# A graph-attention and expert kernel: every third weight block turned on TensorE, splits three units ahead, edge keys compared in groups of 512

## The chip, the cores and the metric

The kernel runs on one core of one Trainium2 chip. The time is that of the device for one execution, in microseconds (us). A core has TensorE (matrix products, PE in the profile), VectorE (DVE), ScalarE (ACT), GpSimd (POOL) and SyncE (SP), each with an instruction queue of its own; they wait for one another through semaphores only. 16 DMA engines move data between HBM and the on-chip memory SBUF; products are accumulated in PSUM, in eight banks.

## The reference

x is 384 rows of 1024 numbers. Six thousand edges (src, dst, type) give an attention mask. The part that matters here:

```python
mask = jnp.full((N, N), -jnp.inf)                 # N = 384
mask = mask.at[src, dst].set(w[edge_type - 1])    # 6144 edges, some repeated: the last one stands
q = x @ wq.T + bq; k = x @ wk.T + bk; v = x @ wv.T + bv           # "outer" products, 1024 x 1024 each
q2 = (q @ wiq.T + biq); k2 = (k @ wik.T + bik); v2 = (v @ wiv.T + biv)   # "inner" products, 16 heads of 64
scores = einsum('hnd,hmd->hnm', q2, k2) / 8 + mask
out = softmax(scores) @ v2                        # then out @ wo.T + bo, added to x
```

x in this is the layer-normed input. Behind it stand a second layer norm and a layer of four live experts (two of them for each row), which the change doesn't touch.

## The kernel before

**Weights.** Each fp32 weight matrix is cut into eight blocks of 128 rows (128 x 1024). Block u (the kernel counts 24 outer ones, 24 inner ones, then 8 of the output) is loaded into one of six buffers `raw`, multiplied by 64 and split into two fp16 halves, high by ScalarE and low by VectorE (`w_part`, lines 1173 and 1488, into the natural-order buffers `wn`, which the traces call `xn` or, once, `vt_hi`), and then turned by one DMA transpose on SyncE's queue (line 425) into `wbt`, one of three buffers; `w` in the traces. SyncE's queue does, in order and for each block: wait for the split, wait until the product three blocks before is done (its buffer is free), transpose, and load the next block into the same `raw` buffer. Blocks 0 and 1 go another way: TensorE turns them in fp32 into two PSUM banks (`weight_turns`, line 747, eight turns), and ScalarE and VectorE evacuate the halves from there straight into `wbt` (lines 1179 and 1505).

**The outer stage.** 24 units, `it` 0 to 3 with k 0 to 5, two row blocks each of q, k and v per `it`. Unit u is 24 matmuls of 384 columns on TensorE (line 718: eight row chunks, three fp16 products each). ScalarE reads the result as fp16 (line 1204), VectorE as fp32 (`y`, line 1546) and subtracts (line 1552). Two PSUM banks alternate, so unit u waits for the `y` of unit u-2. In their program order ScalarE and VectorE do for unit u: `w_ahead`, that is the split of block u+2; VectorE the comparison groups due; then the result of unit u.

**The mask.** Key = 384 src + dst for each edge, 48 columns of 128 edges. A later edge with the same key in the same column must win. GpSimd spreads the keys of four columns (`keyb`, line 603), TensorE turns them (`key_turns`, line 730, four fp32 turns), so that each partition sees the 128 keys of a column as a row, and VectorE compares: four instructions of 128 columns (line 1561), each with `upper`, the pattern of what is later, and adds up the hits. An edge that has a later twin is written to a spare row behind the mask. There are 12 groups of four columns; `keys_per_unit` puts them at units 1 (two), 2 to 11 (one each). GpSimd then scatters each column, 128 values of 4 bytes, into one of two masks in HBM by an indirect DMA (line 622): columns 0 to 23 into mask 0, the rest into mask 1, each scatter behind the landing of the one before on the same mask, since two columns can hold the same key. At the end both masks are read back (line 632), and VectorE lays the second over the first (line 1687), before the first row of scores.

**The inner phases.** Eight phases of three units (q2, k2, v2 for two heads; lines 718 and 848). The attention of phase r runs inside phase r+1 (`att_step`, lines 804 and 806 scores, 694 turns, 830 product with v). Between them four small copies bring the heads' halves to other partitions (`stack_q`, `stack_k`, lines 638 to 648), issued by GpSimd, behind all of the mask's DMAs in its queue. `w_ahead` runs here too. Then follow the output product (`early`, `out_turn`; blocks 48 to 55), the second norm and the experts.

## Time and profile before

| | |
|---|---|
| median of 3 runs | 557.38 us (556.89 to 558.92) |
| the profiled execution | 555.92 us, its span 554.2 us |
| granted TensorE clock | 0.969 |
| TensorE busy | 496.8 us (90%) |
| VectorE | 381.0 us (69%) |
| ScalarE | 268.5 us (48%) |
| GpSimd | 117.2 us (21%) |
| chain that ended last | PE 39%, DMA 24% (20% of it the mask's scatters), DVE 16%, issue 10%, ACT 7% |

The span runs from the first to the last instruction; all numbers of the trace are us from its start. The chain follows the last instruction back to what released it, step by step. A busy TensorE isn't one at its peak, since matmuls overlap and their durations include that: 24 matmuls of 384 columns are listed with 0.33 us each and take 3.9 us together. The DMA share is that of all 16 engines and can exceed 1 where packets wait for one another.

### The profile page before, as it was taken

The page shows a single profiled execution, that of the slowest core. Times are in us where ns is not written, and L with a number is a line of the kernel's source. Part 1 is how long each engine was busy: PE and PEld are TensorE (multiplying, and loading weights), DVE is VectorE, ACT ScalarE, POOL GpSimd, SP SyncE. Part 2 cuts the span into 40 slices and gives each one's busy share as a digit, 9 for nine tenths or more (in the row PEclk, how much of TensorE's full clock was granted, in tenths as well). Part 3 has the DMA queues.
Part 4 walks back from the last instruction along what each step waited for, and adds up shares of the span by engine and source line. Part 5 has one row for each costly group of instructions (what it writes and reads, how often), then busy time and mean ns, then how long its engine had stood idle before and what let it go on. Part 6 is the DMA issues. An engine that isn't in the chain of part 4 may idle for free.

```text
span 554.2 us, 11741 instructions
## 1 busy us (share of the span) xinstructions
PE 496.8 (90%) x4272; PEld 362.5 (65%) x4272; DVE 381.0 (69%) x855; ACT 268.5 (48%) x457; POOL 117.2 (21%) x152
## 2 busy tenths in 40 slices
PE   5979898898839999999999799797999999999986
PEld 5845554454527767776776456764888887788862
DVE  5797784554426777777767654798876676766777
ACT  3523333333517777776775311233555554554651
POOL 4453454344421100111010000142001010000550
PEclk8889999999969999999999789999999999999998
DMA  8499999999977779777776394619789879878933
GB/s 293 176 234 229 228 208 233 228 223 227 226 199 176 187 176 183 187 182 166 181 183 113 78 217 86 192 48 294 217 229 282 242 207 304 269 205 224 298 147 114
DMA packets 181743, 112.10 MB, mean 202 GB/s; under 512 B 125436, under 2 KB 166596, under 8 KB 181704
## 3 DMA queue, kind: packets, MB, share of 16 engines
q1 hardware_dynamic: 175200, 97.01, 71.2%
q0 software_dynamic: 5280, 11.70, 6.9%
q10 hardware_dynamic: 1224, 2.87, 1.4%
q8 instruction: 24, 0.39, 0.3%
q14 instruction: 15, 0.12, 0.1%
HBM read 74.57 MB, written 7.10 MB: 147 GB/s over the span
## 4 chain that ended last, share of the span: by engine, by line
PE 39%; DMA 24%; DVE 16%; issue 10%; ACT 7%; POOL 1%; ACTq 1%; DVEq 1%; POOLq 0%
DMA edge_mask<-val,place 20%; PE bank L1059 12%; PE bank L718 10%; PE bank L1073 7%; DMA w<-xn 3%; DVE xn L1488 2%; PE bank L830 2%; ACT xn L1173 2%; PE bank L694 2%; DVE w L1727 1%; DMA etw<-_L_gnn_edge_type_weights 1%; DVE pt L1482 1%; ACT w L1307 1%; PE bank L848 1%; ACT y L1254 1%
## 5 line engine op out<-in xcount | busy, mean ns | idle before, releaser
L718 PE MATMUL bank<-xt_hi,w 128*128 128x384 f16 (+1 forms) x416 | 98.7, 317 | 13.6 <-DMA w<-xn 10.5
L1059 PE MATMUL bank<-xn,w 128*128 128x224 f16 x800 | 95.3, 259 | 1.8 <-DVE kt_hi L1941 1.2
L1059 PEld LDWEIGHTS bank<-xn,w 128*128 128x128 f16 x800 | 76.6, 98 | 3.6 <-DVE kt_hi L1941 2.1
L1488 DVE SCALAR_TENSOR_TENSOR xn<-raw,xn 128x1024 f16<-128x1024 f32 x53 | 64.9, 1227 | 10.3 <-ACT xn L1173 10.0
L1307 ACT ACTIVATE w<-raw 128x1024 f16<-128x1024 f32 x45 | 47.1, 1053 | 45.8 <-PE bank L1059 26.1
L1727 DVE SCALAR_TENSOR_TENSOR w<-raw,w 128x1024 f16<-128x1024 f32 x45 | 56.1, 1249 | 17.0 <-ACT w L1307 16.7
L718 PEld LDWEIGHTS bank<-xt_hi,w 128*128 128x128 f16 x416 | 40.0, 99 | 41.7 <-issue 6.9
L622 POOL DMA_INDIRECT edge_mask<-val,place x48 | 50.9, 1061 | 67.1 <-DMA edge_mask<-val,place 60.2
L718 PE MATMUL bank<-xt_lo,w 128*128 128x384 f16 (+1 forms) x208 | 64.8, 317 | 0.0
L1173 ACT ACTIVATE xn<-raw 128x1024 f16<-128x1024 f32 x53 | 55.5, 1051 | 9.5 <-DMA w<-xn 9.5
L1231 ACT ACTIVATE probs<-masked,negmax 128x384 f32<-128x384 f32 x48 | 29.5, 614 | 31.3 <-DVE negmax L1627 29.9
L1059 PE MATMUL bank<-negmask,w 128*128 128x224 f16 x160 | 41.4, 259 | 0.0
L1546 DVE TENSOR_SCALAR y<-bank,bias 128x384 f32<-128x384 f32 x32 | 19.6, 614 | 31.4 <-ACT qt_hi L1204 9.9
L718 PE MATMUL bank<-keyb,w 128*128 128x384 f16 x192 | 37.2, 346 | 2.6 <-DVE keyb L1657 1.3
L718 PE MATMUL bank<-qt_hi,w 128*128 128x384 f16 x128 | 35.9, 336 | 0.9 <-issue 0.9
L848 PE MATMUL bank<-w,vt_hi 128*128 128x128 f16 x384 | 35.2, 219 | 0.5 <-DMA w<-xn 0.5
L718 PE MATMUL bank<-kt_hi,w 128*128 128x384 f16 x128 | 34.8, 326 | 0.3 <-DMA w<-xn 0.3
L848 PE MATMUL bank<-w,vt_lo 128*128 128x128 f16 x192 | 33.6, 219 | 0.0
L848 PEld LDWEIGHTS bank<-w,vt_hi 128*128 128x128 f16 x384 | 29.6, 98 | 1.9 <-DMA w<-xn 0.9
L1226 ACT ACTIVATE pt<-bank 128x384 f16<-128x384 f32 x48 | 23.2, 484 | 14.5 <-PE bank L694 14.3
L718 PEld LDWEIGHTS bank<-keyb,w 128*128 128x128 f16 x192 | 19.2, 103 | 15.1 <-issue 4.1
L1073 PE MATMUL bank<-qt_hi,vt_lo 128*128 128x512 f16 (+1 forms) x80 | 26.6, 395 | 2.4 <-DVE qt_lo L1953 2.4
(263 smaller groups left out, 971.9 us busy)
## 6 DMA issues: line engine op xcount, KB each, us to landing
raw<-in_L_ffn_w SPq DMA_DIRECT2D x62, 512.0 KB, 4.7
raw<-in_L_gnn_wq SPq DMA_DIRECT2D x8, 512.0 KB, 5.0
raw<-in_L_gnn_wk SPq DMA_DIRECT2D x8, 512.0 KB, 4.6
raw<-in_L_gnn_wv SPq DMA_DIRECT2D x8, 512.0 KB, 4.4
raw<-in_L_gnn_wiq SPq DMA_DIRECT2D x8, 512.0 KB, 4.6
raw<-in_L_gnn_wik SPq DMA_DIRECT2D x8, 512.0 KB, 4.3
raw<-in_L_gnn_wiv SPq DMA_DIRECT2D x8, 512.0 KB, 4.3
raw<-in_L_gnn_wo SPq DMA_DIRECT2D x8, 512.0 KB, 4.1
```

The lines of the kernel that those rows point to most:

```text
L622: pool.indirect_dma_start(mask_dram[c], bass.IndirectOffsetOnAxis(ap=place[:, b:b + 1], axis=0), val[:, b:b + 1], None).then_inc(mask_writ ...
L718: mm = pe.matmul(acc, w[wi][:, k, :], act[ai][:, k, :], start=(k == 0 and wi == 0 and ai == 0), stop=(k == KD - 1 and wi == 1))
L848: mm = pe.matmul(acc[:, cols], proj["v"][ai][:, k, cols], wb[2][wi][:, k, :], start=(k == 0 and ai == 0 and wi == 0), stop=(k == KD - 1 an ...
L1059: mm = pe.matmul(bank[which][:, 0:CAP], w[wi][:, k, :], xe[ai][:, k, :], start=(k == 0 and wi == 0 and ai == 0), stop=(k == KD - 1 and wi ...
L1073: mm = pe.matmul(out_bank[2 * st + half][0:rows_, :], ht[j % 2][hi_][:, P * st:P * st + rows_], w[wi][:, 512 * half:512 * (half + 1)], sta ...
L1173: act.activation(nat[:, 0, :], raw[k][:], ACT.Copy, scale=W_SCALE).then_inc(w_hi, 1)
L1226: act.activation(pt[kk % 2][0][:].rearrange("p t c -> p (t c)"), turn_bank(f"P{kk}", first, r, par)[:, 0:N], ACT.Copy).then_inc(t3_hi, 1)
L1231: act.activation(probs[k % 3][:], masked[k % 2][:], ACT.Exp, scale=-1.0, bias=negmax[:, k:k + 1], accum_out=rowsum[:, k:k + 1]).then_inc(p ...
L1307: act.activation(wb[b][0][:].rearrange("p k c -> p (k c)"), raw[slot][:], ACT.Copy, scale=W_SCALE).then_inc(f_hi, 1)
L1488: dve.scalar_tensor_tensor(out=nat[:, 1, :], in0=raw[k][:], scalar=W_SCALE, in1=nat[:, 0, :], op0=ALU.mult, op1=ALU.subtract).then_inc(w_l ...
L1546: dve.tensor_scalar(y, (acc or acc_bank[k % 2])[:, 0:N], scale, b, ALU.mult, ALU.add).then_inc(y_ready, 1)
L1727: dve.scalar_tensor_tensor(out=wb[b][1][:].rearrange("p k c -> p (k c)"), in0=raw[slot][:], scalar=W_SCALE, in1=wb[b][0][:].rearrange("p k ...
```

## The change

**Third blocks.** In the outer stage the blocks with k = 2 and 5 are no longer split in SBUF and turned by DMA: TensorE turns them (eight fp32 turns, at the start of unit u for block u+2, where k is 0 or 3), ScalarE and VectorE evacuate them in two halves each, as blocks 0 and 1 before. That is eight blocks. SyncE skips their transposes.

**Splits three ahead.** `w_ahead` at unit u now treats block u+3 instead of u+2, in the outer and the inner stage; the separate split of block 50 (`w_part(8, 2)`) goes.

**Keys by product.** `keyb` is not filled any more. The edge ends come a second time, as a 96 x 128 tile (`ends_i`, two DMAs on ScalarE's queue), as fp16. One matmul of a column of `ends_mul` (384 and 1 in two rows, broadcast) with it puts the 128 keys of a column on all partitions: four fp16 matmuls a group in place of the four fp32 turns. GpSimd makes `ends_mul` between its second and third rstd. The casts and turns of src and dst go.

**Groups.** Comparison j of a group covers its own column and all later ones of the group: 512, 384, 256 and 128 columns, with `later_than` (`upper` and then ones). Edges repeated anywhere among the 512 of a group are thus found; four rows of spare places, one for each column. A scatter waits only for the group before it on the same mask; its four go out one behind the other, mask 0's group first.

**Order.** ScalarE's softplus of the type weights moves from the front to behind the evacuation of block 2. VectorE's loop over `it` 2 and 3 is written out, ScalarE's runs over 1 and 2.

```diff
@@ SyncE
                 u = 6 * it + k
                 sp.wait_ge(w_lo, u + 1)
-                if u < 2:
+                if on_pe(it, k, it < 4):
                     return
-                if u >= 3:
-                    sp.wait_ge(mm_done, u - 2)
-                src = wn_first if u == 2 else wn[k % 3]
+                sp.wait_ge(mm_done, u - 2)
+                src = wn[k % 3]
@@ helpers
+        def on_pe(it, k, outer):
+            return outer and (k % 3 == 2 or (isinstance(it, int) and it == 0 and k < 2))
@@ GpSimd
-            for t in range(T):
+            link(pool.memset(ends_mul_f[:], 0.0))
+            for t in range(2):
                 rstd_of(t, norm_step, 4 * t + 4)
+            link(pool.affine_select(out=ends_mul_f[:], ..., fill=float(N), base=0, ...))
+            link(pool.affine_select(out=ends_mul_f[:], ..., fill=1.0, base=-NB, ...))
+            pool.tensor_copy(ends_mul[:], ends_mul_f[:]).then_inc(ends_mul_ready, 1)
+            rstd_of(2, norm_step, 12)
...
-            pool.wait_ge(edge_step, 1)
-            for n in group_of:
-                pool.tensor_copy(keyb[:, 4 * n:4 * n + 4, :],
-                                 edge[:, 3, 4 * n:4 * n + 4].unsqueeze(2).to_broadcast([P, 4, P])
-                                 ).then_inc(keyb_ready, 1)
...
-            def write_batch(c, b):
-                pool.wait_ge(mask_written[c], 16 * (b % (NB // 2) + 1))
-                pool.indirect_dma_start(...)
-            for n in range(0, GROUPS, 2):
-                pool.wait_ge(places_ready, n + 2)
-                for j in range(4):
-                    for c in range(2):
-                        write_batch(c, 4 * group_of[n + c] + j)
+            def write_group(c, s):
+                pool.wait_ge(places_ready, 2 * s + c + 1)
+                pool.wait_ge(mask_written[c], 16 * (4 * s + 1))
+                for j in range(4):
+                    b = 4 * group_of[2 * s + c] + j
+                    pool.indirect_dma_start(...)
+            for s in range(GROUPS // 2):
+                for c in range(2):
+                    write_group(c, s)
@@ TensorE
             def key_turns(n):
-                pe.wait_ge(keyb_ready, n + 1)
                 if n >= 2:
                     pe.wait_ge(keys_compared, n - 1)
                 for j in range(4):
-                    mm = pe.transpose(score_bank[n % 2][:, P * j:P * (j + 1)], keyb[:, 4 * group_of[n] + j, :], ident[:])
+                    b = 4 * group_of[n] + j
+                    mm = pe.matmul(score_bank[n % 2][:, P * j:P * (j + 1)], ends_mul[:, b:b + 1].to_broadcast([2 * NB, P]),
+                                   ends16[:], start=True, stop=True)
...
+            def turn_ahead(it, k):
+                if k % 3 == 0:
+                    weight_turns(it, k + 2)
             def outer_unit(it, k):
-                w_ready(it, k)
+                turn_ahead(it, k)
+                w_ready(it, k, True)
...
                     if it == 0 and k == 1:
-                        w_ready(0, 1)
+                        pe.wait_ge(ends_ready, 1)
+                        pe.wait_ge(ends_mul_ready, 1)
+                        weight_turns(0, 2)
+                        w_ready(0, 1, True)
                         pe.wait_ge(edge_step, 2)
@@ ScalarE (VectorE's w_ahead is the same)
+            def w_turned_hi(it, k):
+                nth = nth_on_pe(it, k)
+                if not (isinstance(it, int) and it == 0 and k < 3):
+                    act.wait_ge(mm_done, 6 * it + (k - 2))
+                for half in range(2):
+                    act.wait_ge(w_turned, 2 * nth + (half + 1))
+                    ins = act.activation(wb[k % 3][0][:, 4 * half:4 * half + 4, :], bank[half][:]..., ACT.Copy, scale=W_SCALE)
...
-            def w_ahead(it, k):
-                w_part(it if k < 4 else it + 1, (k + 2) % 6)
+            def w_ahead(it, k, outer=False):
+                last = isinstance(it, int) and it == 3
+                if outer and k % 3 == 0 and not (isinstance(it, int) and 6 * it + k == 0):
+                    w_part(it, k + 2, True)
+                if not outer or k % 3 != 2 or (last and k == 5):
+                    w_part(it if k < 3 else it + 1, (k + 3) % 6, outer and not (last and k >= 3))
@@ VectorE
             def compare_keys(n):
...
+                at = 0
                 for j in range(4):
-                    b = 4 * group_of[n] + j
-                    ins = dve.scalar_tensor_tensor(out=same[...], in0=score_bank[n % 2][:, P * j:P * (j + 1)],
-                                                   scalar=edge[:, 3, b:b + 1], in1=upper[:], ...)
+                    b, width = 4 * group_of[n] + j, P * (4 - j)
+                    ins = dve.scalar_tensor_tensor(out=same16[:, at:at + width], in0=score_bank[n % 2][:, P * j:4 * P],
+                                                   scalar=edge[:, 3, b:b + 1], in1=later_than[:, 0:width], ...)
+                    at += width
...
             layer_norm_lo(0, 0, 2)
-            w_turned_lo(1)
+            w_turned_lo(0, 1)
+            w_part(0, 2, True)
...
-            w_part(8, 2)
```

## Rows read from the trace of the kernel before

**Rows 1.** The chain that ended last: start us, length us, what it was.
```profile
10.50 1.28 ACT L1157
...
11.79 0.20 ACT sp_c L1157
...
18.27 0.87 PE bank L747 x8
...
22.30 2.67 DVE biasq L1539
...
35.11 4.82 DMA edge_mask<-val,place
...
149.82 4.94 DMA edge_mask<-val,place
...
157.41 3.29 DMA k<-k
...
161.63 2.88 PE bank L718 x9
...
328.24 3.90 PE bank L718 x24
```

**Rows 2.** Timeline of TensorE: start, length, line, operation; in brackets idle time before.
```profile
8.57 1.09 PE L705 MATMUL bank<-ident,xn 128*128 128x128 f32 x8 [1.56 <-DVE xn L1470]
...
37.21 0.33 PE L718 MATMUL bank<-xt_hi,w 128*128 128x384 f16 x1
...
86.23 0.34 PE L718 MATMUL bank<-xt_hi,w 128*128 128x384 f16 x1 [1.20 <-DMA w<-xn]
...
145.03 0.28 PE L848 MATMUL bank<-w,vt_hi 128*128 128x128 f16 x2 [0.54 <-DMA w<-xn]
...
160.83 0.48 PE L804 MATMUL bank<-k,q 128*128 128x384 f16 x1 [9.13 <-DMA k<-k]
...
291.67 1.14 PE L718 MATMUL bank<-keyb,w 128*128 128x384 f16 x6 [1.30 <-DMA w<-xn]
```

**Rows 3.** Busy times in four windows: PE, PEld, DVE, ACT, POOL, clock, DMA share, GB/s.
```profile
37.20:79.60 42.40, 39.64 (x254) 25.01 (x252) 34.04 (x117) 13.53 (x19) 19.87 (x18) 1.00 1.03 220
...
79.60:136.40 56.80, 48.94 (x294) 27.74 (x293) 29.26 (x46) 18.39 (x25) 22.63 (x23) 1.00 1.05 226
...
178.20:271.70 93.50, 89.94 (x1037) 69.17 (x1036) 68.62 (x190) 69.45 (x145) 10.40 (x20) 1.00 0.79 181
...
400.00:500.00 100.00, 99.41 (x833) 82.19 (x832) 69.36 (x95) 54.69 (x81) 5.12 (x4) 1.00 0.86 247
```

**Rows 4.** Timeline of ScalarE: first evacuation, and the result of unit 23.
```profile
11.91 1.07 ACT L1163 ACTIVATE xt_hi<-bank 128x512 f16<-128x512 f32 x2
...
136.35 0.58 ACT L1204 ACTIVATE vt_hi<-bank,bias 128x384 f32 x1 [3.57 <-PE bank L718]
```

**Rows 5.** Timeline of GpSimd: two of the 48 scatters.
```profile
36.53 1.34 POOL L622 DMA_INDIRECT edge_mask<-val,place  x1 [0.30 <-issue]
...
42.44 0.96 POOL L622 DMA_INDIRECT edge_mask<-val,place  x1 [0.30 <-issue]
```

**Rows 6.** Line 425, the 54 weight transposes: issue to landing.
```profile
DMA to landing us min/median/max: 4.2/5.2/8.1
```

**Rows 7.** Timeline of VectorE in the outer stage's first units.
```profile
19.63 1.28 DVE L1505 SCALAR_TENSOR_TENSOR w<-bank,w 128x512 f16<-128x512 f32 x2
...
24.99 1.23 DVE L1488 SCALAR_TENSOR_TENSOR vt_hi<-raw,vt_hi 128x1024 f16<-128x1024 f32 x1
...
31.60 0.34 DVE L1561 SCALAR_TENSOR_TENSOR same<-bank,edge,upper 128x128 f32<-128x128 f32 x1
...
31.87 0.34 DVE L1561 SCALAR_TENSOR_TENSOR same<-bank,edge,upper 128x128 f32<-128x128 f32 x1
...
34.67 0.61 DVE L1546 TENSOR_SCALAR y<-bank,bias 128x384 f32<-128x384 f32 x1
...
35.80 1.22 DVE L1488 SCALAR_TENSOR_TENSOR xn<-raw,xn 128x1024 f16<-128x1024 f32 x1
```

More of the change, by code:

```diff
@@ new lines, in w_part, with shifted @@
+            def w_part(it, k, outer=False):
+                if on_pe(it, k, outer):
+                    w_turned_hi(it, k)
+                    return
+                act.wait_ge(raw_in[k], 16 * it + 16)
+                if not (isinstance(it, int) and (6 * it + k < 5 or 6 * it + k == 26)):
+                    act.wait_ge(w_landed[k % 3], 32 * it + 16 * (turned(k) - 1))
+                act.activation(wn[k % 3][:, 0, :], raw[k][:], ACT.Copy, scale=W_SCALE).then_inc(w_hi, 1)
+            def shifted(t):
+                act.wait_ge(shift_ready, t)
+                act.activation(xn[:, t, :], x[:, t, :], ACT.Identity, bias=shift[:, t:t + 1],
+                               scale=rstd[:, t:t + 1]).then_inc(xn_ready, 1)
@@ L1609, in _ @@
                     outer_unit(it, k)
-            with dve.Fori(2, 4) as it:
+            for it in range(KEY_ROUNDS, 4):
                 for k in range(6):
-                    w_ahead(it, k)
+                    w_ahead(it, k, True)
                     outer_unit(it, k)
```

198 lines of the change are left out of this document (103 added, 95 removed).

## The prediction

> **What bounds the kernel now.** I read the chain of waits first. From 35 us on it is the edge mask: a scatter, its landing, the next scatter, as far as the one issued at 149.82 us, and behind that the last small stacking copy, `k<-k`, at 157.41 [rows 1]. The mask is the only thing that makes TensorE stand still for long: its first score product comes at 160.83 after 9.13 us of idleness [rows 2], and the clock that it finds then is the low one of its two levels: nine matmuls take 2.88 us [rows 1] where steady 384-column matmuls take 3.90 us for 24, or 1.46 for nine [rows 1].
>
> Beside that chain runs the outer stage (24 units of 24 matmuls). Were the mask free, this stage would set the time, so its own pace matters. A unit needs 3.90 us of TensorE [rows 1]. Unit 3 begins at 37.21 and unit 13 at 86.23 [rows 2], 4.90 us a unit; from there to the end of unit 23 at 136.2 (ScalarE reads the result at 136.35 [rows 4]) are 11 units in 50.0 us, 4.54 each. What opens the gaps is named in the rows: the transposed weights have not landed (1.20 us at 86.23, 0.54 at 145.03 [rows 2]). The loop behind it: ScalarE and VectorE split block u two units ahead, after the result of u-3 has been read; the transpose that follows takes 5.2 us to land in the median and up to 8.1 [rows 6]; two units of TensorE work are 7.8 us. Splitting, issue and landing together don't fit in that. In the windows the DMA engines are as good as full in this stage (share 1.03 and 1.05) and not in the inner one (0.79), where TensorE is busy 89.94 of 93.50 us [rows 3]. So the inner phases are bound by TensorE, the outer stage by the weights' way through split and transpose, the mask by its scatters, and the last of these ends latest.
>
> **The change, part by part.**
>
> *Scatters.* Today each of 48 scatters waits for the one before it on its copy of the mask: 35.11 to 149.82 are 47 steps of 2.44 us [rows 1]. Afterwards a group of four goes out with no wait in between, because the wider comparison finds repeats within 512 edges, and only the next group on the same copy waits. What is left is GpSimd's own issue: 0.96 us and 0.30 between two, 1.26 [rows 5], a group in 5.0 us. The next group on the same copy comes 5.0 us after, which covers a landing of some 4 to 5 us (4.82, 4.94 [rows 1]). 48 x 1.26 = 61 us from about 36.5: last scatter issued at 97, landed at 102, and with the two reads some 6 us behind it (149.82 + 4.94 to the predicated copy at about 160 gives 5) the mask is in by 108. It isn't needed before about 143 (below). There is room for 35 us.
>
> A row shows a price for these scatters that the minimum hides: the one at 36.53 took 1.34 us instead of 0.96, while VectorE split a block in SBUF from 35.80 to 37.02 [rows 5, 7]. And the other way round: VectorE's 8-column `biasq` took 2.67 us [rows 1] beside GpSimd's copies to `keyb`, which ended at 24.9. With up to one such stretch for two thirds of the units the scatters come to 1.5 us each, 72 us in all, still in time. This is what the Trainium skill says, in SBUF — State Buffer, SBUF: two separate sides: VectorE with two SBUF inputs or in a two-port mode and a reading GpSimd instruction lock each other out for a whole instruction. By that rule, the trace agrees, denser scatters can be held at any split; it would change the issue, not the sum.
>
> *Comparison.* Four instructions of 128 columns become 512, 384, 256 and 128. The pitch today is 0.27 us (31.60 to 31.87 [rows 7]); 128 columns at the rate of a 1024-column split (1.22 us less a fixed 0.15, or 1.04 ns a column [rows 7]) are 0.13, so 0.14 is fixed. The new pitches are 0.67, 0.54, 0.41 and 0.27, together 1.89 against 1.09. With its three small followers a group costs 1.54 today (two from 31.60 to 34.67 [rows 7]), so 2.34 afterwards: +0.80 a group, 12 groups. VectorE's work in three units is then: one block evacuated from PSUM in two halves (1.20, from 19.63 [rows 7]), two blocks split in SBUF (1.15 apart each), three results with their low parts (1.13 each: 34.67 to 35.80 [rows 7]) and three groups (7.02): 13.9 us, 4.64 a unit. TensorE's is 3.92 + 0.24 for four key products (each half of today's 0.11 for an fp32 pass, an estimate) + a third of eight transposes at 0.87 (18.27 [rows 1]) = 4.45. VectorE therefore becomes the bound as long as there are groups to compare. Unit u may start when the result of u-2 is read.
>
> *Where unit 3 begins.* ScalarE's softplus steps leave the front. Its first evacuation came at 11.91 although TensorE's turns were done by 9.66 and half of them by 9.1 [rows 2, 4]; I take 2.6 us. It comes back: before unit 1 TensorE now turns block 2 (0.87), ScalarE must evacuate it (half the turns and two halves of 0.55: 1.6 after unit 0's end), then do softplus (three steps of 0.20 and a table load of 1.28 [rows 1], 1.9) and split block 3 (1.05). Unit 0 ended at 23.4 and now ends at 20.8, so VectorE can split block 3 at 20.8 + 1.6 + 1.9 + 1.05 = 25.4; today the like step stands at 24.99 [rows 7]. From there to y of unit 1 are 9.7 us today (34.67), of which 0.3 is a stretched split; with two dearer groups 11.0. y(1) starts at 36.4 and ends at 37.0, and unit 3 begins there: today 37.21 [rows 2]. Sum of the start: 0, between -3 (the groups' cost hidden) and +1.5.
> On that table load the row shows the next activation at 11.79, straight behind it [rows 1]. The Trainium skill, ScalarE: Activation LUTs, What ACT_TABLE_LOAD costs, adds a drain of about 1.38 us to the load. No such gap stands in this trace; by the page unit 3 would be 1.4 us later and the forecast 538.1, which my range holds.
>
> *Units 3 to 12.* From the end of y(1) at 37.0 to that of y(10) are nine groups and nine results at 3.47 and splits of 10.5 in all: 41.7, so unit 12 starts at 78.7 and unit 13 at 82.7. Today 86.23: -3.5.
>
> *Units 13 to 23.* No groups any more; VectorE's work is 7.1 us for three units. Splits are three ahead, so the transpose of block u can go as soon as buffer u-3 is free and has two units of 4.2 = 8.4 us, with the split done: enough for 5.2 and, just, for 8.1 [rows 6]. DMA work a unit: a load plus a transpose is 0.79 x 6.23 = 4.9 engine us in the inner phases, a load alone about 0.86 x 2.1 = 1.8 in the expert stage [rows 3] (512 KB at its 247 GB/s), so a transpose 3.1 and a mean unit afterwards 1.8 + 2/3 x 3.1 = 3.9, below 4.2. So TensorE bounds: 11 x 3.92 + 3 x 0.87 = 45.7 against 50.0. Unit 23 ends at 128.4 instead of 136.2: outer stage -7.8 in all.
>
> *Inner phase 0* loses its two waits for weights (0.54 and a like one of 0.32 [rows 2]): -0.9.
>
> *The mask's stall.* The first three chunks of phase 1's product were done at 151.5, the scores came at 160.83: -9.3 [rows 2]. What is late next: the stacking copies. They are queued on GpSimd behind the mask (four issues of 0.55); with that queue empty they go once k is split, 2 us before phase 1 begins, and land in about 2. VectorE's predicated copy (1.44) and a split come after v of phase 0 and are done about 1 us after the scores; this same work stands there today. So the gain is whole. The clock: 2.88 - 1.46 = -1.4.
>
> *Output weights.* Block 49 is split and transposed a unit earlier; the 1.30 us wait at 291.67 [rows 2] goes: -1.3. The other phases keep their order of work, and TensorE is full there: 0. GpSimd's new constants (two selects, a copy) stand ahead of the third rstd, in an idle time of 1.3 us; two more small DMAs on ScalarE's queue (0.45 each) delay inputs that are needed 2 us after they land: 0.
>
> **Sum.** -7.8 - 0.9 - 9.3 - 1.4 - 1.3 = -20.7. The profiled execution took 555.92, so 535.2; the median of the runs is 557.38, 1.5 higher, so 536.7.
>
> **Rivals.**
> A, the weights still set the outer pace. For it: landings of up to 8.1 us, a DMA share above 1. Against: a third of the transposes gone. Then outer and phase 0 gain nothing: -12.0, 545.4.
> B, the start and the groups cost less than I count (the two 2.6 us of the start kept, VectorE's groups hidden, 0.2 a unit): -20.7 - 4.6, 532.1. For it: TensorE alone could go at 4.45. Against: the sum of VectorE's own pitches.
> C, the inner phases pay: transposes now go at a unit's start, beside the stacking copies, at 0.5 us a phase for eight phases, +4: 540.7. For it: `k<-k` took 3.29 us in a full stretch [rows 1]. Against: it has 4 us of slack.
> D, the four scatters don't overlap: still 2.44 apart, and the mask lands at 160 as now. Only block 49's wait goes: 556.1, no change. For it: one queue issues all of them. Against: its issue takes 0.96.
> E, slower: VectorE, now busy nearly without a break up to unit 12, holds GpSimd's scatters. The mask is in at 34.6 + 48p + 10. From p = 2.1 us a scatter on it is the bound again, from 2.5 the kernel is slower than before; at 2.6 it is in at 169.4, 9.5 later than today: about +8, 565. Against: the worst stretch in the rows, one split for one scatter, gives 1.5 on the mean.
>
> **How the numbers follow.** Forecast 0.56, A 0.14, B 0.13, C 0.09, D 0.03, E 0.03, something else, evenly, 0.02. The forecast's own spread is 532 to 542 (unit pitch on VectorE 4.4 to 4.9, the start's -3 to +1.5). The range takes in B and A: 529.5 to 546.0. A measurement tells about 0.5% from no change, 2.8 us: faster by more than that 0.93, within it 0.03, slower 0.04.
>
> **What would show it.** In the changed profile: comparisons of 0.7, 0.6, 0.5 and 0.35 us and VectorE with no idle time in units 3 to 12 at 4.6 us; scatters in fours 1.3 apart, the last before 105; ScalarE's reads of units 13 to 23 at 3.9, with 4.8 where a turned block is due; no wait of over 2 us at the first scores; no wait at the output weights. A wait for transposed weights in most units would be A; a chain through scatters up to the first scores D or E. The forecast is wrong as a whole if the mask still lands last.

## The result, and the profile after

| | before | after |
|---|---|---|
| median, us | 557.13 (554.71 to 558.92, 4 runs) | 539.18 (537.48 to 540.93, 4 runs) |
| ratio, 95% interval | | 0.9681 (0.9632 to 0.9729) |
| profiled execution, its span | 555.92, 554.2 | 537.48, 535.7 |
| granted TensorE clock | 0.969 | 0.987 |
| TensorE / VectorE / GpSimd busy | 496.8 / 381.0 / 117.2 | 493.8 / 386.5 / 113.7 |
| first scores of phase 1 start | 160.83 | 143.97 |

The kernel is faster by 3.2%. The forecast was 536.7 with a range of 529.5 to 546.0: the time lies in it, 2.5 us above the likeliest value. Medians and ranges are of all executions; a ratio and its interval are of mean times without executions over 1.5% above the kernel's fastest, which matters in one place, the version with both edits, where the two slowest of six are left out.

The page of the profile after, its chain by line:

```profile
## 4 chain that ended last, share of the span: by engine, by line
PE 49%; DVE 23%; issue 10%; ACT 8%; DMA 6%; ACTq 1%; POOL 1%; DVEq 1%; SPq 0%
```

DMA is 6% of the chain now and was 24% before: the mask's scatters are off it. The chain in order of time (start, length, what) shows who took their place:

```profile
36.20 5.74 PE bank L734 x24
...
56.29 1.89 DVE same L1605 x8
...
59.60 1.22 DVE xn L1538
60.82 1.89 DVE same L1605 x8
...
116.43 19.51 PE bank L734 x120
...
137.08 0.94 ACT xn L1206
...
139.37 4.46 DMA k<-k
...
144.45 1.46 PE bank L734 x9
...
156.66 4.59 DMA k<-k
```

Up to unit 12 VectorE's comparisons (L1605) and splits (L1538) alternate in it, then TensorE runs units of 3.90 us end to end, and at the beginning of the inner phases two stacking copies stand in it. The nine matmuls behind the first scores take 1.46 us where they took 2.88 [rows 1]: TensorE's granted clock is at the higher of its two levels there.

The timeline of TensorE (start, length, line, operation, idle before) at unit 3, at the first scores of phases 1 and 2, and at the beginning of the output product:

```profile
36.20 0.32 PE L734 MATMUL bank<-xt_hi,w 128*128 128x384 f16 x1 [2.03 <-DVE y L1589]
...
143.97 0.32 PE L830 MATMUL bank<-k,q 128*128 128x384 f16 x1 [2.13 <-DMA k<-k]
...
161.38 0.34 PE L830 MATMUL bank<-k,q 128*128 128x384 f16 x1 [0.45 <-DMA k<-k]
...
273.58 1.14 PE L734 MATMUL bank<-keyb,w 128*128 128x384 f16 x6 [1.26 <-DVE v L1696]
```

Beside [rows 2]: unit 3 starts 1.0 us earlier, the 9.13 us before the first scores are 2.13, and the 1.30 us before the output product are there as before with another releaser. Busy times in windows that answer to [rows 3] (PE, PEld, DVE, ACT, POOL, clock, DMA share, GB/s), and ScalarE's read of unit 23's result, 8.18 us earlier than in [rows 4]:

```profile
37.20:79.60 42.40, 42.29 (x282) 26.71 (x281) 41.32 (x127) 13.97 (x21) 32.95 (x32) 0.96 0.82 179
79.60:128.40 48.80, 48.36 (x306) 30.07 (x305) 29.48 (x45) 17.25 (x27) 19.75 (x18) 1.00 0.97 236
```
```profile
128.17 0.58 ACT L1240 ACTIVATE vt_hi<-bank,bias 128x384 f16<-128x384 f32 x1 [2.38 <-PE bank L734]
```

VectorE is busy 41.32 of 42.40 us as long as there are groups to compare, TensorE 48.36 of 48.80 afterwards. TensorE is full in the first window too (42.29), but at a granted clock of 0.96; which of the two sets the pace there is taken up behind the experiments. The DMA share fell from 1.03 and 1.05 to 0.82 and 0.97.

One comparison group on VectorE, with the result's read behind it, and GpSimd's scatters, one of them the longest of the 48:

```profile
42.30 0.75 DVE L1605 SCALAR_TENSOR_TENSOR same<-bank,edge,later_than 128x512 f16<-128x512 f32 x1
...
42.97 0.62 DVE L1605 SCALAR_TENSOR_TENSOR same<-bank,edge,later_than 128x384 f16<-128x384 f32 x1
...
43.50 0.48 DVE L1605 SCALAR_TENSOR_TENSOR same<-bank,edge,later_than 128x256 f16<-128x256 f32 x1
...
43.91 0.35 DVE L1605 SCALAR_TENSOR_TENSOR same<-bank,edge,later_than 128x128 f16<-128x128 f32 x1
...
44.58 0.61 DVE L1589 TENSOR_SCALAR y<-bank,bias 128x384 f32<-128x384 f32 x1
```
```profile
95.25 0.96 POOL L640 DMA_INDIRECT edge_mask<-val,place  x1 [0.30 <-issue]
96.52 2.01 POOL L640 DMA_INDIRECT edge_mask<-val,place  x1 [0.30 <-issue]
...
101.37 0.97 POOL L640 DMA_INDIRECT edge_mask<-val,place  x1 [0.30 <-issue]
102.33 0.81 POOL L648 DMA_DIRECT2D negmask<-edge_mask  x1
105.78 0.78 POOL L648 DMA_DIRECT2D keyb<-edge_mask  x1 [2.63 <-DMA edge_mask<-val,place]
```

The scatters follow one another without waits, the last is issued at 101.37 (149.82 before [rows 1]), and the mask is read back from 102 on.

**Where the 18.4 us came from.** ScalarE's reads of unit 23 and of each phase's v give the balance of the two profiled executions, after minus before: -8.2 at the end of the outer stage, -9.3 after inner phase 0, -18.7 after phase 1, and -18.0 to -18.1 from phase 2 to the last. So the big steps are two, the outer stage and phase 1. The output product and the expert layer add -0.4 between them.

### The profile page after: what moved, and what is told of

Its sections match the earlier page's. It is cut to its first block, busy times and chain, and to the rows that moved or that the text cites. A ratio compares the mean times of both kernels' runs of the same rounds, so it can differ in the third digit from the quotient of the medians.

```text
span 535.7 us, 11816 instructions
## 1 busy us (share of the span) xinstructions
PE 493.8 (92%) x4334; PEld 364.4 (68%) x4334; DVE 386.5 (72%) x862; ACT 268.7 (50%) x465; POOL 113.7 (21%) x144
## 4 chain that ended last, share of the span: by engine, by line
PE 49%; DVE 23%; issue 10%; ACT 8%; DMA 6%; ACTq 1%; POOL 1%; DVEq 1%; SPq 0%
PE bank L734 20%; PE bank L1085 13%; PE bank L1099 6%; DMA w<-xn 3%; DVE xn L1538 3%; DVE same L1605 3%; ACT xn L1206 2%; PE bank L856 2%; PE bank L710 2%; DMA k<-k 2%; DVE w L1772 1%; DVE y L1589 1%; DVE pt L1518 1%; DMA x<-in_x 1%; ACT w L1343 1%
## 5 line engine op out<-in xcount | busy, mean ns | idle before, releaser
L1538 DVE SCALAR_TENSOR_TENSOR xn<-raw,xn 128x1024 f16<-128x1024 f32 x46 | 56.4, 1228 | 12.5 <-ACT xn L1206 12.3
L640 POOL DMA_INDIRECT edge_mask<-val,place x48 | 53.0, 1104 | 17.3 <-issue 13.1
L1206 ACT ACTIVATE xn<-raw 128x1024 f16<-128x1024 f32 x46 | 48.2, 1053 | 10.6 <-DMA w<-xn 10.5
L734 PE MATMUL bank<-qt_hi,w 128*128 128x384 f16 x128 | 34.8, 327 | 0.3 <-issue 0.3
L679 POOL DMA_INDIRECT keyb<-normed_rows,tok x10 | 11.4, 1136 | 81.2 <-PE bank L1069 74.5
```

The source lines that it names most:

```text
L640: pool.indirect_dma_start(mask_dram[c], bass.IndirectOffsetOnAxis(ap=place[:, b:b + 1], axis=0), val[:, b:b + 1], None).then_inc(mask_writ ...
L734: mm = pe.matmul(acc, w[wi][:, k, :], act[ai][:, k, :], start=(k == 0 and wi == 0 and ai == 0), stop=(k == KD - 1 and wi == 1))
L1206: act.activation(wn[k % 3][:, 0, :], raw[k][:], ACT.Copy, scale=W_SCALE).then_inc(w_hi, 1)
L1538: dve.scalar_tensor_tensor(out=wn[k % 3][:, 1, :], in0=raw[k][:], scalar=W_SCALE, in1=wn[k % 3][:, 0, :], op0=ALU.mult, op1=ALU.subtract). ...
```

## The experiments

Three questions: which part of the change is needed for which part of the gain; where the 2.5 us that are missing went; and, after the first two of these runs, why the parts alone brought so little.

**One part left out, or one alone.** The first run puts the old order of the scatters back, each behind the landing of the one before on its mask:

```
-            def write_group(c, s):
-                pool.wait_ge(places_ready, 2 * s + c + 1)
-                pool.wait_ge(mask_written[c], 16 * (4 * s + 1))
+            def write_batch(c, b):
+                pool.wait_ge(mask_written[c], 16 * (b % (NB // 2) + 1))
```

> The changed kernel with the old order of scatters: each waits for the landing of the one before on its mask, and the two masks alternate. Everything else stays. Theory (the mask's chain sets the end, whatever the outer stage does): unit 23 still ends near 128, but the first scores wait for the mask until 155 to 160, since 47 steps of 2.3 to 2.44 us lie between; the time is 552 to 557 us, next to that of the kernel before. Rival (the weights' way through split and transpose was the real bound, the scatters only ran beside it): the scatters go faster with a third of the transposes gone, under 2.0 us apart, and the time stays within 3 us of the changed kernel's 539.

Measured 553.32 us (549.69 to 557.82), ratio to the kernel before 0.9922 (0.9880 to 0.9963). The outer stage ends as early as after the change (unit 23 read at 128.31), and TensorE then waits:

```profile
157.10 0.48 PE L829 MATMUL bank<-k,q 128*128 128x384 f16 x1 [15.10 <-DMA k<-k]
```

So the whole outer gain of 8 us is worth little by itself, as the expectation said: the mask ends it with a wait of 15.10 us instead of 9.13. The grouped scatters are worth 14 us on top of the rest.

The second is the reverse, the kernel before with the wide comparison and the grouped scatters and nothing else (its `keyb` copies on GpSimd, splits two ahead, every block by DMA):

> The kernel before with one part of the change alone: comparisons of 512, 384, 256 and 128 columns, and scatters in groups of four without a wait inside. Keys still come by GpSimd's copies and fp32 turns, splits stay two ahead, all blocks but two go by DMA transpose. Theory (the sum's terms are separate): only the stall at the first scores and the clock behind it go, -9.3 and -1.4, and the wider comparisons stay hidden, because the weights pace the units at 4.5 to 4.9 us: 546 to 547 us. Rival (the outer stage pays for the denser scatters, or the mask is late still): over 550.

Measured 560.48 us (554.13 to 566.57), ratio 1.0005 (0.9952 to 1.0058). No gain at all, and the expectation of 546 to 547 was wrong. The third is the changed kernel with every third block turned by DMA again (block 2 excepted) and everything else kept, the splits three ahead too:

```
-            return outer and (k % 3 == 2 or (isinstance(it, int) and it == 0 and k < 2))
+            return outer and isinstance(it, int) and it == 0 and k < 3
...
-                if k % 3 == 0:
-                    weight_turns(it, k + 2)
```

> The changed kernel with the third blocks back on the DMA transpose; only blocks 0, 1 and 2 are turned on TensorE. Splits three ahead and the grouped scatters stay. Theory (the DMA engines are full with a load and a transpose a unit, about 4.9 engine us): the units go at 4.5 to 4.9 us instead of 4.2 in 13 to 23 and 4.6 in 3 to 12, with waits for transposed weights: 5 to 8 us more than the changed kernel, 544 to 547. Rival (it was the split three ahead alone that freed the units; the latency, not the throughput): within 1.5 us of the changed kernel, or faster by the turns saved on TensorE, 536 to 540.

Measured 550.87 us (548.07 to 553.36), ratio 0.9859 (0.9795 to 0.9923), more above the changed kernel (11.7 us) than I had expected. The timelines of TensorE show that both lose it in the same place, the kernel with the groups alone first, then the one with all blocks by DMA:

```profile
117.55 0.48 PE L721 MATMUL bank<-xt_hi,w 128*128 128x384 f16 x1 [7.96 <-DMA w<-xn]
```
```profile
126.22 0.48 PE L734 MATMUL bank<-xt_hi,w 128*128 128x384 f16 x1 [9.57 <-DMA w<-xn]
```

A single wait of 8 and of 10 us for one transposed block. In the second kernel, in windows of 4 us, the last two numbers being the DMA share and GB/s:

```profile
108.00:112.00 4.00, 3.17 (x20) 1.67 (x18) 2.02 (x4) 1.01 (x2) 0.78 (x1) 1.00 1.14 256
...
116.00:120.00 4.00, 0.65 (x4) 0.20 (x2) 1.18 (x2) 0.58 (x1) 0.00 (x0) 1.00 1.49 73
120.00:124.00 4.00, 0.00 (x0) 0.00 (x0) 0.00 (x0) 0.00 (x0) 0.00 (x0) 0.56 0.80 77
```

The DMA engines' share is 1.49 and then 0.80, and they move 73 and 77 GB/s, where the windows before moved some 250. I call this the collapse below. Before it, at 107.07 and 111.07, GpSimd had issued the two reads of the mask back from HBM (576 KB each, one of which took 14.7 us); the transposes beside them took up to 13.1 us where the longest in the kernel before took 6.7 in the outer stage. In the kernel with the groups alone the reads went out at 102.33 and 105.41 and a transpose issued at 104.09 took 13.2 us. This is the new theory: with the scatters fast, the mask is read back in the middle of the outer stage, and read and transposes obstruct each other.

**The reads held back.** The same two kernels, with GpSimd waiting ahead of the two reads until the outer stage's 24 products are done:

```
+            pool.wait_ge(mm_done, 24)
             for c, dst in enumerate((negmask[:], over)):
```

> The changed kernel with every third block turned by DMA again (as in the run before), and GpSimd held ahead of the mask's two reads back until 24 units' products are done. In the run without the hold the reads were issued at 107.07 and 111.07, one 576 KB read took 14.7 us, the transpose beside them 13.1 us, and TensorE then sat idle 9.57 us for that block; the outer stage's last result was read at 140.31. Theory now: it is the reads that collide with the transposes when all blocks go by DMA. Then the 9.57 us disappear, the last outer result is read at 128 to 132, the reads go out at about 129 and the first scores start at 145 to 150; about 541 to 546 us. Rival: the transposes' own traffic is too much, read or no read. Then the last outer result stays at 138 or later, and the time at 550 or more.

Measured 544.35 us (541.33 to 549.44), ratio 0.9748 (0.9648 to 0.9849): as the theory said. The wait of 9.57 us is gone (the longest left in the stage for a transposed block is 1.73 us) and the last result of the outer stage is read 12.4 us earlier than without the hold:

```profile
127.90 0.58 ACT L1236 ACTIVATE vt_hi<-bank,bias 128x384 f16<-128x384 f32 x1 [2.38 <-PE bank L735]
```

That is as early as with every third block on TensorE (128.17). So for the pace of the outer stage the turns of every third block on TensorE weren't needed; what else the change brought is enough. What the kernel loses against the changed one it loses in phases 0 and 1, where the reads now go:

```profile
132.82 0.34 PE L735 MATMUL bank<-kt_hi,w 128*128 128x384 f16 x1 [1.06 <-DMA w<-xn]
...
140.09 0.28 PE L874 MATMUL bank<-w,vt_hi 128*128 128x128 f16 x2 [3.20 <-DMA w<-xn]
...
150.03 0.48 PE L830 MATMUL bank<-k,q 128*128 128x384 f16 x1 [4.28 <-DMA k<-k]
```

> The kernel before with grouped comparisons and scatters alone, and the same hold on the mask's reads. Without the hold: reads issued at 102.33 and 105.41, the transpose beside them 12 to 13 us, TensorE idle 7.96 us at 117.55, last outer result read at 148.69 (136.35 in the kernel before), first scores later by as much, and no gain in all. Theory: with the reads held, the wait of 7.96 us goes, the last outer result is read at 138 to 142 (the wait of 3.87 us at 91.4 stays), the first scores start at 152 to 156 where before had 160.8: 548 to 553 us. Rival, that the scatters' faster pace itself slows the weights: last outer result at 146 or later, 557 or more.

Measured 556.60 us (554.57 to 565.94), ratio 0.9975 (0.9927 to 1.0023). The first half came as expected: no wait of 7.96 us, the last outer result at 140.62 instead of 148.69, the transposes of the stage back to 6.3 us at most. The second half did not: the reads met the transposes of phase 0, TensorE waited 1.72 us at 142.19 and 4.26 at 150.53, and the first scores started at 162.07, not at 152 to 156. The collision moved with the reads, and the sum stayed. The outer stage still ends 4.3 us behind the kernel before. The dearer comparison with splits only two ahead is the likely reason, but no run separates it: TensorE waited for transposed blocks (3.93 us at 45.48, 1.13 at 61.48, 0.72 at 71.47, 2.03 at 92.16), as it had in the kernel before (1.66 at 62.34, 1.20 at 86.23, 1.89 at 109.30).

**The 2.1 us at the first scores.** This is the landing of the stacking copy of k (issue to landing, min/median/max of 8), before and after the change:

```profile
DMA to landing us min/median/max: 1.9/1.9/3.3
```
```profile
DMA to landing us min/median/max: 3.1/3.9/4.6
```

Twice as slow, although the DMA engines' share isn't higher (0.77 in the window from 159.50 to 253.00, 0.79 in its like in [rows 3]). With splits three ahead, the transpose goes out as a unit starts. In phases 2 to 7 of the changed kernel it is issued 3.4 us ahead of this copy; in the kernel before, the last one had gone out 6 us ahead of it and the next followed 0.1 to 0.2 us behind, and the copy took 1.9 to 2.2 us. The next run keeps two transposes away:

```
                 sp.wait_ge(mm_done, u - 2)
+                if u in (28, 31):
+                    sp.wait_ge(stacked[0 if u == 28 else 1], 64)
```

> The changed kernel, with SyncE holding the transposes of blocks 28 and 31 until the four stacking copies of inner phases 0 and 1 have landed. Theory (the stacking copies land slowly, 4.46 us issued at 139.37 against a median of 1.9 in the kernel before, because a transpose runs beside them): the copy of k lands in 2 to 3 us, the wait of 2.13 us at 143.97 falls under 0.5 and the 0.45 at 161.38 goes, and the time falls by about 2 us, 0.996 of the changed kernel's, 536.5 to 538. Rival: the copies are slow for another reason (the weight loads, or their own two in a row). Then nothing changes but the blocks arrive later: same to 2 us slower.

Measured 537.36 us (535.69 to 539.62), ratio 0.9620 (0.9558 to 0.9682). The two copies now land in 1.8 and 3.1 us (4.46 and 4.59 after the change):

```profile
140.77 1.77 DMA k<-k
```

Both waits are gone, and one of 1.19 us for a held block stands at 147.12. From unit 23's read to the first scores it is 13.1 us instead of 15.8, and phase 1 takes 17.66 us; it took 19.52 after the change, and 20.45, 19.62 and 18.76 in three more profiled executions without the hold (below: the changed kernel again, the groups spread, the softplus in front). Of this the medians show 1.8 us, within the intervals and without the changed kernel measured beside it, and the profiled execution itself was no faster (537.99 against 537.48), since its unit 3 began 1.4 us later. So the mechanism rests on the trace and not on the time.

> The changed kernel with ScalarE making its halves of the stacks before it splits the next weight block, in every inner phase. The split is 1.1 us of ScalarE ahead of the copies. Theory: what holds the first scores is the last copy of k (issued 139.37), which waits for ScalarE's copy; it goes out about 1 us earlier, the wait of 2.13 us at 143.97 falls by about 1, the time by 0.5 to 1.2. Rival: the copy that lands last does not hang on ScalarE's, or the block that is split later is what is late next: no change, within 0.5 us either way.

The move of the stacks, in ScalarE's loop over a phase's three units:

```
                 for m in range(3):
                     k6 = 3 * i + m
-                    w_ahead(it, k6)
                     if m == 1:
                         stack(2 * r + (U_INNER + 1), q2_hi[i])
                     elif m == 2:
                         stack(2 * r + (U_INNER + 2), k2_hi[i])
+                    w_ahead(it, k6)
```

Measured 547.55 us (545.62 to 549.08), ratio 0.9802 (0.9741 to 0.9863): 8 us slower, outside both expectations. Phase 1's first scores came 15.1 us after unit 23's read, against 15.8 after the change; the changed kernel unedited, profiled again below, had 15.2, so a gain isn't shown. The six phases from phase 2 on took 19.77 us each instead of 18.70 (in the first profile of the changed kernel one of them took 19.32). VectorE's list for a unit is the low half of the split, then the attention steps. ScalarE's high half now came later, VectorE stood at the split, and the attention behind it slipped. The same place in a phase of the changed kernel and of this one:

```profile
224.10 1.23 DVE L1538 SCALAR_TENSOR_TENSOR xn<-raw,xn 128x1024 f16<-128x1024 f32 x1 [0.30 <-ACT xn L1206]
```
```profile
229.01 1.23 DVE L1538 SCALAR_TENSOR_TENSOR xn<-raw,xn 128x1024 f16<-128x1024 f32 x1 [0.98 <-ACT xn L1206]
```

It stands 0.68 us longer in this unit. In the next one it stands 0.42 us at the split, where it had stood not at all, and the split starts 0.38 us later behind k's low half. Together that is the 1.07 us a phase: the move cost 6.4 us in six phases.

**The softplus.** ScalarE's three softplus steps back at the front of its list, as in the kernel before:

> The changed kernel with the three softplus activations back at the front of ScalarE's list, ahead of the first layer norm's evacuations. In the forecast this part of the change was worth some 3 us to the first evacuation (11.91 in the kernel before, 8.98 after) and then was lost in part to VectorE's chain. Theory: the softplus then holds the first evacuation until about 11.5, and what stays of it at the start of unit 3 (36.20) is 0.5 to 1.5 us: 539.5 to 541. Rival A: the later stages take up all of it, no change. Rival B: all of it stays, 2.5 to 3 us, 542.

Measured 543.75 us (541.76 to 548.76), ratio 0.9745 (0.9685 to 0.9804), 4.2 us above the changed kernel run beside it (539.52): rival B, and larger than its 2.5 to 3 us. ScalarE waits there for a DMA that lands later than it did, behind the two that the change adds to the same queue:

```profile
11.12 0.20 ACT L1223 ACTIVATE sp_a<-etw 128x4 f32<-128x4 f32 x1 [3.31 <-DMA etw<-_L_gnn_edge_type_weights]
...
12.98 1.07 ACT L1184 ACTIVATE xt_hi<-bank 128x512 f16<-128x512 f32 x2
```

The first evacuation comes at 12.98 instead of 8.98, and unit 3 starts at 40.71 instead of 36.20: all of it stays. (Unit 3 started between 36.20 and 37.59 in five profiled executions of kernels that don't differ up to there, so 1 us of such a difference is scatter.)

**The groups spread out.** Since VectorE bounds the units that have a group, and units 13 to 23 leave it idle, two groups in every three units over the first 18:

```
-        keys_per_unit = [[0, 2, 1, 1, 1, 1], [1, 1, 1, 1, 1, 1]]
+        keys_per_unit = [[0, 1, 1, 0, 1, 1]] * 3
```

> The changed kernel with its 12 comparison groups spread: at k = 1, 2, 4 and 5 of the first three rounds (units 1 to 17) instead of two at unit 1 and one at each of 2 to 11. Theory (VectorE is the bound of units 3 to 12, at 4.6 us a unit, and its two groups at unit 1 hold unit 3): unit 3 starts 2.3 us earlier, units 3 to 12 go at 4.3 (TensorE's own), unit 13 starts near 77 instead of 82; the last group is compared at about 105, its scatters land by 125, in time for the first scores: 4.5 to 5.5 us less than the changed kernel, 534. Rival (TensorE or the transposes bound these units, and VectorE only looks full): within 1.5 us of the changed kernel, 538 to 540.

Measured 535.84 us (534.61 to 536.59), ratio 0.9606 (0.9548 to 0.9665). Unit 3 is read 2.2 us earlier, as expected, and unit 12 3.1 us earlier (79.14 against 82.25), not the 5 that 77 for unit 13's start meant: from unit 3's result to unit 12's are 39.3 us, 4.37 a unit. Unit 23 is read at 125.45 instead of 128.17. So the median lies 3.3 us under the changed kernel's, short of the 4.5 to 5.5 expected and outside the rival's 1.5. TensorE is busy in all of the 45.8 us from 36.2. The price is hidden: the last scatter is issued at 109.42 instead of 101.37, and the mask isn't needed before 141.

> Two edits on the changed kernel that did no harm alone: the comparison groups spread two in every three units over the outer stage's first 18 (536 us alone), and SyncE holding the transposes of blocks 28 and 31 until the stacking copies have landed (537 us alone, first scores 13.1 us behind the outer stage's last result instead of 15.8). They sit in different stretches (36 to 110 us and 133 to 162 us), so theory expects their gains to add: 533 to 535 us, first scores at 138 to 140, 0.955 of the kernel before. Rival: the held blocks or the mask's later reads (110 and 114 us) take it back, 536 or more.

Measured 535.33 us, ratio 0.9540 (0.9473 to 0.9606), without its two slowest; by the medians it is 0.955. The six executions lay between 530.95 and 542.41, and the profiled one was the slowest. It shows the collapse again, in a kernel that has every third block on TensorE:

```profile
124.76 0.50 PE L736 MATMUL bank<-xt_hi,w 128*128 128x384 f16 x1 [7.47 <-DMA w<-xn]
```

The same two windows follow, first of this execution and then of the one with the groups spread alone. GpSimd's and SyncE's issues around them differ by under 1 us:

```profile
112.00:116.00 4.00, 4.00 (x30) 2.77 (x28) 2.79 (x5) 2.53 (x4) 0.77 (x1) 1.00 1.27 129
116.00:120.00 4.00, 1.29 (x8) 0.58 (x6) 1.89 (x3) 0.58 (x1) 0.02 (x1) 1.00 1.36 90
```
```profile
112.00:116.00 4.00, 4.00 (x29) 2.79 (x28) 2.58 (x5) 2.53 (x4) 0.78 (x1) 1.00 1.15 293
116.00:120.00 4.00, 4.00 (x26) 2.26 (x24) 2.73 (x4) 1.53 (x2) 0.00 (x0) 1.00 1.03 375
```

The reads took 14.3 and 13.9 us in the one and 6.8 and 5.9 in the other, and TensorE waited 7.47 us or not at all. Up to there the two kernels do the same, so it looks like a matter of chance in each execution; the wide range of the times fits, but no kernel was profiled both with and without it. The low clock of this execution is no cause of the wait: it is granted 1.00 up to 120 us, with TensorE standing since 117, and 0.72 and 0.50 in the two windows of 4 us after that. The next run is the changed kernel once more, for the small differences:

> The changed kernel once more, unedited, beside the two others of this call on the same chip, so that differences of under one per cent can be read. 537 to 541 us.

Measured 539.52 us (538.74 to 541.31), ratio 0.9649 (0.9599 to 0.9699). In its profiled execution, as in the first, no wait stands behind the reads. Its narrow range, on the same chip as the wide one before, speaks against the chip as the cause of that. The last run takes the reads away from the version with both edits, which leaves out most of the mask (8 KB of each 576 are read, so the attention uses another mask):

```
+            link(pool.memset(over, 0.0))
             for c, dst in enumerate((negmask[:], over)):
-                pool.dma_start(dst, mask_rows[c]).then_inc(mask_in, 16)
+                pool.dma_start(dst[:, 0:1, 0:16], mask_rows[c][:, 0:1, 0:16]).then_inc(mask_in, 16)
```

> The version with both edits (groups over 18 units, transposes of blocks 28 and 31 held), with the mask's two reads back of 576 KB cut to 8 KB each, so the mask that the attention then uses is not the edges'; everything else is left. Its profiled execution with the full reads lost 7.47 us at 124.76 for a block whose transpose took 13.4 us, beside reads of 14.3 and 13.9 us and 90 to 129 GB/s moved, where the same reads in the run with the spread groups alone took 6.8 and 5.9 us and cost nothing; its six executions went from 530.95 to 542.41. Theory: the collapse happens in some executions and not in others, whenever a read back is in flight beside transposes, and it makes most of that spread. Then without the reads all executions lie within about 4 us, at 529 to 534, and no transpose of the outer stage takes over 8 us. Rival: the spread has another cause, the granted clock (0.972 in that profile) or the scatters; then the executions still reach 538 or more.

Measured 531.32 us, six executions between 531.23 and 533.38, ratio 0.9499 (0.9442 to 0.9557). The spread of 11.5 us is down to 2.2, and no execution comes near 538, on a chip where the kernel before ranged from 555.90 to 566.07. Of the transposes' landings, which were expected under 8 us, the trace gives one for the outer stage, 7.3 us. The fastest of the version with the reads, 530.95, is as fast: at its best it pays nothing for them.

## Why the prediction was right, and where not

**The scatters** were right in their mechanism. They went out in fours, 1.27 us apart where nothing held them (95.25 to 96.52). The mean issue was 1.10 us, and the last went out at 101.37, where I said 97 from the minimum and 109 from a bad mean. Rivals D and E fell with that. What held single scatters up are VectorE's splits, as I had read from one row: each of the ten that took over 1.2 us overlaps one, the longest with 2.01 us. The other direction went with the `keyb` copies: `biasq` took 0.17 us instead of 2.67. Both fit what the Trainium skill says in SBUF — State Buffer, SBUF: two separate sides, of VectorE and GpSimd locking each other out.

**The comparison** was right to a few hundredths: pitches of 0.67, 0.53, 0.41 and 0.27 us, and 2.28 from the group's first instruction to the result's read (42.30 to 44.58) where I had 2.34.

**The start** was forecast as 37.0 and came at 36.20, inside the bounds of -3 to +1.5 around 37.2; in four more executions of kernels that are the same up to there it came at 36.34 to 37.59. VectorE could split block 3 at 24.31, not at 25.4. The softplus run says that the near-zero of my sum was two larger terms: it starts unit 3 4.5 us later, 1.1 of it because the types' weights land later (its table load stands at 11.58, at 10.50 before [rows 1]). So moving it gave some 3.4 against the kernel before, and what else was changed there, the turned block and the dearer groups, took some 2.4 back; the split is worked out, not measured part by part. The table load: the one at 21.75 took 1.28 us and the next activation started at 23.05, straight behind it. The Trainium skill, ScalarE: Activation LUTs, What ACT_TABLE_LOAD costs, adds 1.38 us of drain, which neither trace shows.

**Units 3 to 12, VectorE-bound.** Forecast 45.7 us from unit 3's start to unit 13's, measured 46.0 (36.20 to about 82.2). In this execution TensorE is busy in 45.8 of them, because unit 3 took 5.74 us instead of 3.90, at the lower clock level for part of it. Which engine set the pace is seen in the second profile of the changed kernel: there the clock stayed at 1.00, unit 3's result was read at 40.44 instead of 41.98, and unit 12's at 82.17 all the same (82.25), with TensorE idle for 1.8 us between 44 and 112. VectorE takes up what TensorE gains, and with fewer groups the same nine units took 39.3 us instead of 41.7. **Units 13 to 23, TensorE-bound:** 45.7 forecast, 46.0 measured. The stage as a whole: -8.2 instead of -7.8. Rival A is out and rival B too, since the groups did show.

The size was right, a reason was not. I let the turned third blocks and the earlier splits share the credit for the pace, by a balance of DMA time. With all blocks by DMA and the reads out of the way the stage ended just as early, at 127.90. So the third blocks aren't needed for the pace. That it is the splits three ahead which bring it is likely but argued: with splits two ahead and the reads held, the stage took 103.6 us from unit 3's start to unit 23's read instead of 91.0, with transposed blocks as the waits, but that kernel lacked the keys by product too. What the third blocks bring is that the mask's reads pass, most of the time: 12 us in the execution profiled without them (128.17 against 140.31), of which my expectation for that run had only half.

**The reads of the mask** I had costed at 6 us on the mask's own path and at nothing for anyone else. The prediction missed this mechanism, which cost two of the kernels 8 and 10 us in one wait. That it cost the changed kernel nothing (its ten executions lie between 537.48 and 541.31) is luck, as far as the prediction goes. Timing may be the reason: its first read goes out at 102.33 and the next transpose at 107.83, since the block between them is TensorE's. But with the groups spread a transpose went out 0.4 us ahead of the first read (109.99 and 110.39), and that execution passed too.

**The mask's stall and the clock** were to give -9.3 - 1.4 = -10.7, and gave -9.4 from v of phase 0 to v of phase 1: 7.0 from the wait (9.13 by the row, to 2.13), 1.4 from the nine matmuls, and 1.0 from elsewhere in the phase, part of it the clock, which was 0.64 over the whole of 160.83 to 166.00. The step that failed is "with that queue empty they land in about 2". The copy of k landed in 4.5, and the scores waited 2.13 us (3.9 and 1.96 in the second profile). That is rival C's mechanism, transposes beside the stacking copies. I had given it 0.5 us in each of eight phases. It costs about 2 us at the first scores, 0.6 us in phase 2 of this one execution (none in the second profile), and nothing in the others, which took 18.70 us as before although their copies landed as late. Holding the transposes back for the copies removed the wait at the first scores.

**Phase 0** gained 1.1 instead of 0.9. **Block 49's wait** was mis-read: -1.3 forecast, 0 measured. The block was indeed there, but TensorE waits for VectorE's low half of v (1.26 us) in the same place. In the kernel before, that step ends at 291.48 and the wait at 291.67: it had stood behind the other wait all the time. I hadn't asked what is late next there.

Sum: -20.7 forecast; +1.3 for block 49, +1.3 and +0.6 for the stacking copies, -0.4 and -0.2 for the outer stage and phase 0 give -18.1, and the profiled executions differ by -18.4.

**What stays open.** Which two transfers obstruct each other in the collapse (read and transpose, or read, transpose and the 512 KB loads, one of which took 13.5 us in it), and what decides whether it happens. Shown is that it goes with the reads. That it comes in some executions of one program and not in others rests on the range of its times. It may also be behind the wide range of the kernel before, whose executions beside the first four of these runs went from 554.94 to 572.67; that was not tried.

## What to carry to other kernels

When a chain of small DMAs is shortened, ask where the large transfer at its end will now fall and what is in flight there; here the faster scatters alone gained nothing, because the read behind them landed among the weight transposes. A wait that goes uncovers what stood behind it, so name the next one with its own landing time in its new company (the copies that took 1.9 us took 4.5). And a change of order inside one engine's list, made for one phase, is paid in every phase: look at who stands in order behind it on the other engines.

The fastest complete kernels here are the changed one with the groups spread over 18 units, 535.84 us and steady (534.61 to 536.59), and the same with two transposes held, 535.33 us but from 530.95 to 542.41. The medians don't tell them apart.

## What the runs showed of the hardware

- Reads of 2 x 576 KB through GpSimd's queue beside weight transposes: in some executions transfers in flight take 9 to 15 us instead of 4 to 7, at 73 to 129 GB/s instead of 210 to 375 and a DMA share of 0.8 to 1.5. It happened in the profiled executions of three kernels (groups alone, all blocks by DMA, both edits). It did not in the two of the changed kernel, nor in the one with the groups spread, whose issue times are within 1 us of those with both edits.
- The stacking copy of k, 48 KB inside SBUF, took 1.9 to 2.2 us from issue to landing in seven phases of the kernel before, where the last DMA transpose had been issued 6 us ahead (3.3 in the first, behind the mask's reads). It took 3.1 to 4.6 us in the changed kernel, where one had been issued 2.6 to 3.4 us ahead, and 1.8 and 3.1 us where the transposes were held.
- Transposes of the outer stage issued between 36 and 126 us landed in 5.2 to 6.3 us with the reads held (groups alone), and in up to 13.2 without the hold.
- The clock follows a stall: with TensorE standing since 117, the granted clock was 1.00 up to 120 us and 0.50 from 124 to 128 (both edits).
